# Half of the maxima units of a loop body in pairs on two row halves of the array, around the 32-column group, and one extra unit at the loop's start instead of four

## The chip, the cores and the metric

The kernel runs on the eight cores of one Trainium2 chip. Each core holds the whole sequence of 2048 tokens (rotated, so that its own 256 come first) and writes 256 rows of the output; the cores exchange nothing. The metric is the device time in microseconds of the slowest core, as a median over runs.

## What is computed

A transformer block of the Macaron form on x of 1 x 2048 x 128: half a feed-forward block, multi-head attention with 16 heads of 64, half a feed-forward block again, each behind a layer norm.

```python
x = x + 0.5 * _L0_ffn_ref(_layernorm(x), w_gate, w_up, w_down)
x = x + _L0_attn_ref(_layernorm(x), ...)      # q, k, v of 16 heads, softmax over 2048 keys
x = x + 0.5 * _L0_ffn_ref(_layernorm(x), w_gate, w_up, w_down)
...
    scores = jnp.einsum('bihd,bjhd->bhij', q, k) / scale
    attn = jax.nn.softmax(scores, axis=-1)
    out = jnp.einsum('bhij,bjhd->bihd', attn, v)
```

The softmax subtracts a shift from each query's scores. Any shift near the row's maximum gives the same result, so the kernel may take the maximum from less exact scores than those that it exponentiates.

## The kernel before, in words

Set-up computes the first feed-forward block and the second layer norm for all 2048 tokens, one key matrix that all heads share (KK: its rounded part in rows 0 to 63, the rest in rows 64 to 127), the values (TT), and for each of 8 blocks of 512 columns (two heads times 256 own queries) the projected queries (QQ, the rounded part in both halves of the rows).

The attention loop has 64 steps, eight to a block. A step takes 256 keys. For each step TensorE (PE) computes scores (four matmuls of 512 columns, L1200 and L1201), ScalarE exponentiates them twice, to fp16 (Ph) and to fp32, and GpSimd subtracts the two to get a remainder (Pl). PE then multiplies the values with Ph (products_hi, L1248, all 128 columns of the array) and, later, with Pl, and adds up both (products_lo_and_sums, L1272 and L1275, on four strips of 32 columns, which run side by side). In the text the latter, 32 matmuls for four steps, is **the 32-column group**.

Ahead of a block its shift must be known. For this the 512 queries of a block are multiplied with all 2048 keys once more, in 16 **units** (score_tile, L1024: one matmul of 128 queries by 512 keys with all 128 rows of the array). VectorE (DVE) takes the maximum of each unit (L803). When the 16 units of a block are through, six short DVE instructions (shift_stage) turn the maxima into the shift, two of them behind each of the first three units of the next block (shift_stages_at). Then PE transposes the shift (the job "nm", L995), DVE copies it (L909), and SyncE (SP) sends it by DMA into the rows of QL that the scores of the next block use.

Units, nm, and two more jobs of each block ("sums", L1224, and "out", L1232, which scale a finished block and multiply it with the output matrix) write to two PSUM banks in turn: a job waits until DVE has read the job before the last (job_free). All engines work through their instructions in the order in which they are written.

The loop runs over **bodies** of four steps (DOUBLE_CYCLES, cycles 1, 3, 5, ...). Two bodies make a block: one with the jobs sums and out (cycles 5, 9, 13, ..., a **sums body**) and one with the job nm behind its first scores (cycles 3, 7, 11, ..., a **shift body**, and the place where nm stands its entry). Where the units of a body go is set by UNIT_SLOTS and units_behind: a slot is a place behind one of the body's scores or products, and "remainders" is the place behind the 32-column group, which ends the body. How many units a body has is set by units_of: 26 are done before the loop (AHEAD), then 8 in each body, and CATCH_UP extra ones in its first cycles. So the first two bodies have 10 units, the ten behind them 8, and body 25 has 2. In the last steps (SHARED) DVE takes half of each remainder (L926) from GpSimd.

Of the kernel before, what the change touches and what calls it, by code (L numbers as in the profile page):

```python
# [15 lines left out]
F32 = mybir.dt.float32  # L16
# [46 lines left out]
EARLY = 2  # L63
CATCH_UP = 4
SHIFT_STAGES = 6
# [141 lines left out]
def units_behind(cycle, what):  # L207

    units = units_of_double(cycle)
    room = {"second scores": len(units) > 8, "fourth product": len(units) > 9, "remainders": 2}  # L210
    at = 0
    for slot in UNIT_SLOTS:
        n = int(room.get(slot, 1))
        if slot == what:
            return units[at:at + n]
        at += n


def maxima_behind(cycle, *slots):

    return [("max", unit) for what in slots for unit in units_behind(cycle, what)]


def jobs_of(cycle):

    return (shifts_due(cycle) + maxima_behind(cycle, UNIT_SLOTS[0]) + sums_due(cycle)
            + maxima_behind(cycle, *UNIT_SLOTS[1:8]) + products_due(cycle) + maxima_behind(cycle, UNIT_SLOTS[8]))

# [13 lines left out]
def build(nc, z, wq, wk, wv, fcq_w, fcq_b, fck_w, fck_b, fcv_w, fcv_b, fco_w, fco_b, w_gate, w_up, w_down,  # L242
          out):
    ctx = ExitStack()
    with ctx:
# [9 lines left out]
        XT = sb("XT", [P, SEQ], F32R)  # L255
        XTL = sb("XTL", [P, SEQ], F32R)
        X1T = sb("X1T", [P, SEQ])
        OUT = sb("OUT", [P, OWN_TILES, EMBED])
# [112 lines left out]
        shift_chain = sem("shift_chain")  # L371
        k1_written = sem("k1_written")
        stored = sem("stored")
# [57 lines left out]
        def _(sp):  # L431
# [13 lines left out]
            for what, i in MOVED_STEPS:  # L445
                wait_hi(sp, what, i)
                if what == "K":
                    sp.dma_start(K1[0:DK, tokens(i)].bitcast(F32), KK[0:DK, tokens(i)].bitcast(F32)
                                 ).then_inc(k1_written, 16)
                else:  # L450
                    for a in range(2):
                        sp.dma_start(QQ[half(1 - a), queries_of(i, a)].bitcast(F32),
                                     QQ[half(a), queries_of(i, a)].bitcast(F32)).then_inc(queries_written[i], 16)
# [263 lines left out]
        def _(dve):  # L717
# [233 lines left out]
            for cycle in DOUBLE_CYCLES:  # L951
# [4 lines left out]
                for due in sums_due(cycle):  # L956
                    job(*due)
                for _, unit in maxima_behind(cycle, *UNIT_SLOTS[1:8]):
                    unit_job(unit)
# [5 lines left out]
                for due in products_due(cycle):  # L965
                    job(*due)
                if cycle < LAST_DOUBLE:
                    share(2 * cycle + 2)
# [17 lines left out]
        def _(pe):  # L986
# [33 lines left out]
            def score_tile(full, block_, unit):  # L1020

                chunk, tile = divmod(unit, TPB)
                row = QB * block_ + P * tile
                return nc.tensor.matmul(full, QQ[:, row:row + P], KK[:, tokens(chunk)], start=True, stop=True)  # L1024

            def around(what, i):
# [177 lines left out]

            def job(kind, n):
                index = JOB_INDEX[kind, n]
# [5 lines left out]
                if kind == "max":  # L1212

                    block_, unit = n
                    if unit == 0:
                        pe.wait_ge(queries_written[block_], 16 * 2)
                    last = score_tile(full, block_, unit)
                elif kind == "nm":
# [69 lines left out]
            def find_maxima(cycle, slot):  # L1288

                for due in maxima_behind(cycle, slot):  # L1290
                    job(*due)

            for cycle in DOUBLE_CYCLES[:-1]:
# [15 lines left out]
                products_hi(s + 2)  # L1309
                find_maxima(cycle, "third product")  # L1310
                scores(t + 3)
                find_maxima(cycle, "fourth scores")
                products_hi(s + 3)
                find_maxima(cycle, "fourth product")
                for due in products_due(cycle):
                    job(*due)
                for n in range(4):
# [59 lines left out]
```

## Time and profile before

| | |
|---|---|
| time, median of 3 runs | 243.63 us (241.78 to 243.66) |
| time of the profiled execution | 243.59 us |
| its span on the slowest core, first to last instruction | 241.8 us |
| spans of the eight cores | 239.4 to 241.8 us |
| busy, share of the span: PE, ScalarE, GpSimd, DVE | 96%, 73%, 68%, 66% |
| maxima units (L1024) | 128, mean 495 ns |
| DVE reductions of them (L803) | 128, mean 688 ns |

Lines such as L1024 are lines of the kernel. A PE instruction's time runs from its start to the end of its last result, so neighbours overlap; the distance from start to start says what a place costs. PEld are the weight loads. Where a row ends with a bracket, it says how long the engine was idle before it and what ended that.

### The profile page before, as it was taken

What the parts mean: (1) busy time and instruction counts of PE and PEld (TensorE: products, weight loads), DVE (VectorE), ACT (ScalarE), POOL (GpSimd) and SP (SyncE); (2) the same over time, 40 slices, a digit from 0 to 9 for tenths busy, and PEclk for the clock granted to TensorE, in tenths of its full rate; (3) what the DMA queues carried; (4) which work ended last, traced back from release to release, by engine and by line L of the source; (5) the groups of instructions that cost most, each with busy time, mean ns of one, the idle gap of its engine ahead of it and who ended that gap; (6) DMA issues with size and microseconds to landing.
All of it is one profiled execution on the core that took longest, in us unless ns stands there. A gap on an engine that the chain in (4) does not pass through costs nothing.

```text
span 241.8 us, 4389 instructions; the slowest of 8 cores (239.4 to 241.8 us)
## 1 busy us (share of the span) xinstructions
PE 231.6 (96%) x1573; PEld 153.5 (63%) x1573; DVE 158.7 (66%) x382; ACT 175.8 (73%) x252; POOL 163.3 (68%) x128
## 2 busy tenths in 40 slices
PE   7899999999889999999999999999999999999975
PEld 7879878677555556556665755666565565455474
DVE  1598867998776777557676755776576565353552
ACT  3388988877956779497687948759794886989411
POOL 6436843909797687697958859796795975867010
PEclk9999999999979999999999999999999999999999
DMA  5960001233100000000000000000000000000000
GB/s 124 262 126 4 1 3 43 54 79 67 24 0 0 1 3 0 1 3 1 0 3 0 0 5 0 0 3 1 0 3 1 0 3 0 1 5 0 0 3 23
DMA packets 6926, 5.11 MB, mean 21 GB/s; under 512 B 1127, under 2 KB 6456, under 8 KB 6904
## 3 DMA queue, kind: packets, MB, share of 16 engines
q1 hardware_dynamic: 5960, 4.24, 7.7%
q10 hardware_dynamic: 944, 0.59, 0.9%
q8 instruction: 13, 0.21, 0.4%
q14 instruction: 9, 0.07, 0.1%
HBM read 3.09 MB, written 0.13 MB: 13 GB/s over the span
## 4 chain that ended last, share of the span: by engine, by line
PE 86%; DVE 9%; issue 1%; ACT 1%; DMA 1%; POOLq 0%; POOL 0%; DVEq 0%; ACTq 0%
PE banks L1024 14%; PE banks L1248 12%; PE banks L1272 11%; PE banks L1200 11%; PE banks L1201 10%; PE banks L1016 5%; DVE pm L803 5%; PE banks L1282 4%; PE banks L1088 3%; PE banks L995 3%; PE banks L1232 3%; PE banks L1112 2%; PE banks L1124 2%; DVE Pl L926 1%; PE banks L1140 1%
## 5 line engine op out<-in xcount | busy, mean ns | idle before, releaser
L519 POOL TENSOR_TENSOR Pl<-work,Ph 128x1024 f16<-128x1024 f32 (+1 forms) x63 | 124.1, 1994 | 33.4 <-ACT work L685 33.3
L803 DVE TENSOR_REDUCE pm<-banks 128x1 f32<-128x512 f32 x128 | 85.7, 688 | 27.5 <-PE banks L1024 27.1
L675 ACT ACTIVATE Ph<-banks 128x1024 f16<-128x1024 f32 x64 | 65.7, 1027 | 33.5 <-PE banks L1201 33.4
L685 ACT ACTIVATE work<-banks 128x1024 f32<-128x1024 f32 x63 | 64.7, 1028 | 0.0
L1024 PE MATMUL banks<-KK,QQ 128*128 128x512 f32 x128 | 60.1, 495 | 2.0 <-DVE pm L803 1.4
L1200 PE MATMUL banks<-QQ,KK 128*128 128x512 f32 x128 | 52.1, 407 | 1.3 <-DMA QL<-shift_rows 0.5
L1201 PE MATMUL banks<-QL,K 66*128 66x512 f32 x128 | 50.6, 395 | 0.0
L1248 PE MATMUL banks<-Ph,TT 128*128 128x512 f16 x128 | 39.0, 392 | 0.0
L1024 PEld LDWEIGHTS banks<-KK,QQ 128*128 128x128 f32 x128 | 23.4, 192 | 21.0 <-DVE pm L803 7.7
L1272 PE MATMUL banks<-Pl,TT 128*32 128x512 f16 x256 | 31.0, 381 | 0.0
L1275 PE MATMUL banks<-Pl,ones 128*32 128x512 f16 x128 | 30.9, 381 | 0.0
L1275 PE MATMUL banks<-Ph,ones 128*32 128x512 f16 x128 | 30.9, 381 | 0.0
L1200 PEld LDWEIGHTS banks<-QQ,KK 128*128 128x128 f32 x128 | 24.4, 190 | 9.2 <-issue 2.2
L1201 PEld LDWEIGHTS banks<-QL,K 66*128 66x128 f32 x128 | 24.4, 190 | 5.2
L1272 PEld LDWEIGHTS banks<-Pl,TT 128*32 128x32 f16 x256 | 11.3, 96 | 15.4 <-POOL Pl L519 2.5
L1248 PEld LDWEIGHTS banks<-Ph,TT 128*128 128x128 f16 x128 | 7.9, 100 | 15.9 <-issue 10.6
L926 DVE TENSOR_TENSOR Pl<-work,Ph 128x512 f16<-128x512 f32 x13 | 10.8, 834 | 8.1 <-ACT work L685 8.1
L1282 PE MATMUL banks<-ident 128*128 128x128 f32 x90 | 14.4, 321 | 1.5 <-POOL ident L471 1.5
L884 DVE SCALAR_TENSOR_TENSOR X<-banks,rsum,X 128x128 f32<-128x128 f32 x32 | 9.8, 347 | 7.5 <-PE banks L1232 7.2
L1282 PEld LDWEIGHTS banks<-ident 128*128 128x128 f32 x90 | 13.4, 233 | 2.0 <-POOL ident L471 1.5
L932 DVE COPY fo_u<-banks 64x512 f32<-64x512 f32 x8 | 5.6, 695 | 12.0 <-PE banks L1275 12.0
L1016 PE MATMUL banks<-XT,w_t 128*128 128x512 f32 (+1 forms) x28 | 11.2, 404 | 0.0
(141 smaller groups left out, 292.5 us busy)
## 6 DMA issues: line engine op xcount, KB each, us to landing
X<-in_z SPq DMA_DIRECT2D x4, 256.0 KB, 7.4
QQ<-QQ SPq DMA_DIRECT2D x16, 64.0 KB, 2.0
fo_u<-in_fco_w SPq DMA_DIRECT2D x1, 512.0 KB
K<-KK SPq DMA_DIRECT2D x4, 128.0 KB, 2.2
fq<-in_fcq_w SPq DMA_DIRECT2D x1, 256.0 KB, 4.7
fk<-in_fck_w SPq DMA_DIRECT2D x1, 256.0 KB, 5.1
fv<-in_fcv_w SPq DMA_DIRECT2D x1, 256.0 KB, 5.6
w_int<-in_w_gate ACTq DMA_DIRECT2D x1, 192.0 KB, 4.8
```

What stands on the lines that cost most here:

```text
L519: nc.gpsimd.tensor_tensor(Pl[:, t % RING, part], Pf[:, t % 2, part], Ph[:, t % RING, part], ALU.subtract).then_inc(lo_ready, 1)
L675: nc.scalar.activation(Ph[:, t % RING, :].rearrange("p (k q) -> p k q", k=KPS), scores, ACT.Exp)
L685: nc.scalar.activation(Pf[:, t % 2, :].rearrange("p (k q) -> p k q", k=KPS), scores, ACT.Exp).then_inc(exp_done, 1)
L803: return nc.vector.reduce_max(pm[:, block_ % 2, tile, chunk:chunk + 1], full, AXX)
L1016: last = nc.tensor.matmul(full, w_t[:, w, P * c:P * (c + 1)], x[:, columns], start=part == 0, stop=part == 1)
L1024: return nc.tensor.matmul(full, QQ[:, row:row + P], KK[:, tokens(chunk)], start=True, stop=True)
L1200: nc.tensor.matmul(S[t % 2][:, k, :], KK[:, keys], QQ[:, tokens(g)], start=True, stop=False)
L1201: last = nc.tensor.matmul(S[t % 2][:, k, :], K1[0:SCORE_ROWS, keys], QL[0:SCORE_ROWS, tokens(g)], start=False, stop=True)
L1248: nc.tensor.matmul(UB, TT[:, KPS * js + k, :, :].rearrange("p a d -> p (a d)"), Ph[:, s % RING, QB * k:QB * (k + 1)], start=js == 0 and k ...
L1272: nc.tensor.matmul(UB[rows, :], TT[:, KPS * js + k, 0, rows], lo, start=False, stop=final, skip_group_check=True)
L1275: last = nc.tensor.matmul(SUMB[32 * n:32 * (n + 1), :], ones16[:, :], part, start=first, stop=final)
L1282: nc.tensor.matmul(bank[:, 0:P], ident[:, :], ident[:, :], start=True, stop=True)
```

## The change

Of the eight units of a body, four now use only half of the rows of the array each and are issued as two pairs: half_tile takes rows 0 to 63 with the rounded keys in KK, and rows 64 to 127 with a copy of the rounded keys in K_below, which lies in the storage of XTL (free after the first feed-forward block). One pair stands directly ahead of the 32-column group ("fourth product"), one directly behind it ("remainders"). The other four units stay as they were. The units of "third product" and "fourth scores" fall away, the job out moves from behind the last product to ahead of the last scores, and on DVE the reductions of the pair ahead of the group move behind the additions of out. CATCH_UP goes from 4 to 1, so that the first body has 9 units, each later one 8, and body 25 has 5; with it the steps that DVE shares begin at 54, not at 52. SyncE issues four more DMAs in set-up, which copy the keys into K_below, each after a wait for the end of the first feed-forward block.

```diff
--- before.py
+++ after.py
@@ -61,7 +61,7 @@
 MAX_BANKS = 3
 UNITS_PER_CYCLE = 4
 EARLY = 2
-CATCH_UP = 4
+CATCH_UP = 1
 SHIFT_STAGES = 6
 STAGES_PER_UNIT = 2
 HEAD_COLUMNS = EMBED + 2
@@ -207,7 +207,8 @@
 def units_behind(cycle, what):
 
     units = units_of_double(cycle)
-    room = {"second scores": len(units) > 8, "fourth product": len(units) > 9, "remainders": 2}
+    room = {"second scores": len(units) > 8, "third product": len(units) > 9, "fourth scores": 0,
+            "fourth product": 2, "remainders": 2}
     at = 0
     for slot in UNIT_SLOTS:
         n = int(room.get(slot, 1))
@@ -224,7 +225,7 @@
 def jobs_of(cycle):
 
     return (shifts_due(cycle) + maxima_behind(cycle, UNIT_SLOTS[0]) + sums_due(cycle)
-            + maxima_behind(cycle, *UNIT_SLOTS[1:8]) + products_due(cycle) + maxima_behind(cycle, UNIT_SLOTS[8]))
+            + maxima_behind(cycle, *UNIT_SLOTS[1:6]) + products_due(cycle) + maxima_behind(cycle, *UNIT_SLOTS[6:]))
 
 
 JOBS = [job for cycle in DOUBLE_CYCLES for job in jobs_of(cycle)] + [("out", BLOCKS - 1), ("sums", BLOCKS - 1)]
@@ -254,6 +255,7 @@
         XN = sb("XN", [P, TILES, EMBED])
         XT = sb("XT", [P, SEQ], F32R)
         XTL = sb("XTL", [P, SEQ], F32R)
+        K_below = XTL
         X1T = sb("X1T", [P, SEQ])
         OUT = sb("OUT", [P, OWN_TILES, EMBED])
         stats = sb("stats", [P, TILES, 6])
@@ -447,6 +449,10 @@
                 if what == "K":
                     sp.dma_start(K1[0:DK, tokens(i)].bitcast(F32), KK[0:DK, tokens(i)].bitcast(F32)
                                  ).then_inc(k1_written, 16)
+
+                    sp.wait_ge(h_ready, NTB * HC)
+                    sp.dma_start(K_below[half(1), tokens(i)].bitcast(F32), KK[0:DK, tokens(i)].bitcast(F32)
+                                 ).then_inc(k_below_written, 16)
                 else:
                     for a in range(2):
                         sp.dma_start(QQ[half(1 - a), queries_of(i, a)].bitcast(F32),
@@ -955,7 +961,7 @@
                     unit_job(unit)
                 for due in sums_due(cycle):
                     job(*due)
-                for _, unit in maxima_behind(cycle, *UNIT_SLOTS[1:8]):
+                for _, unit in maxima_behind(cycle, *UNIT_SLOTS[1:6]):
                     unit_job(unit)
                 share(2 * cycle)
                 share(2 * cycle + 1)
@@ -964,6 +970,8 @@
                     share(2 * cycle + 3)
                 for due in products_due(cycle):
                     job(*due)
+                for _, unit in maxima_behind(cycle, *UNIT_SLOTS[6:8]):
+                    unit_job(unit)
                 if cycle < LAST_DOUBLE:
                     share(2 * cycle + 2)
                 if block_ends(cycle + 1):
@@ -1022,6 +1030,16 @@
                 chunk, tile = divmod(unit, TPB)
                 row = QB * block_ + P * tile
                 return nc.tensor.matmul(full, QQ[:, row:row + P], KK[:, tokens(chunk)], start=True, stop=True)
+
+            def half_tile(full, block_, unit, a):
+
+                if a == 1:
+                    pe.wait_ge(k_below_written, 16 * NTB)
+                chunk, tile = divmod(unit, TPB)
+                row = QB * block_ + P * tile
+                keys = (KK, K_below)[a]
+                return nc.tensor.matmul(full, QQ[half(a), row:row + P], keys[half(a), tokens(chunk)], start=True,
+                                        stop=True)
 
             def around(what, i):
                 own = columns_of(what, i)
@@ -1202,7 +1220,7 @@
                                             QL[0:SCORE_ROWS, tokens(g)], start=False, stop=True)
                 last.then_inc(scores_ready, 1)
 
-            def job(kind, n):
+            def job(kind, n, rows=None):
                 index = JOB_INDEX[kind, n]
                 if index >= 2:
                     pe.wait_ge(job_free, index - 1)
@@ -1214,7 +1232,7 @@
                     block_, unit = n
                     if unit == 0:
                         pe.wait_ge(queries_written[block_], 16 * 2)
-                    last = score_tile(full, block_, unit)
+                    last = score_tile(full, block_, unit) if rows is None else half_tile(full, block_, unit, rows)
                 elif kind == "nm":
                     pe.wait_ge(shift_ready, n + 1)
                     last = transpose(full[0:2 * TPB, 0:P], shift_parts[:, :, :].rearrange("p a t -> p (a t)"))
@@ -1287,8 +1305,13 @@
                 around(what, i)
             def find_maxima(cycle, slot):
 
-                for due in maxima_behind(cycle, slot):
-                    job(*due)
+                found = maxima_behind(cycle, slot)
+                if len(found) < 2:
+                    for due in found:
+                        job(*due)
+                else:
+                    for rows, due in enumerate(found):
+                        job(*due, rows=rows)
 
             for cycle in DOUBLE_CYCLES[:-1]:
                 t, s = 2 * cycle, 2 * cycle - 2
@@ -1308,12 +1331,12 @@
                 find_maxima(cycle, "third scores")
                 products_hi(s + 2)
                 find_maxima(cycle, "third product")
+                for due in products_due(cycle):
+                    job(*due)
                 scores(t + 3)
                 find_maxima(cycle, "fourth scores")
                 products_hi(s + 3)
                 find_maxima(cycle, "fourth product")
-                for due in products_due(cycle):
-                    job(*due)
                 for n in range(4):
                     products_lo_and_sums(s + n)
                 find_maxima(cycle, "remainders")
```

On PE, the end of a sums body: before, from the fourth scores to the group (KK,QQ is a unit, Ph,TT a product_hi, GG,fo_u the job out, Pl,TT at 32x512 the group's first):

```order
L1024 MATMUL banks<-KK,QQ 128x512 [waits job_free]
L1200 MATMUL banks<-QQ,KK 128x512 [waits exp_done]
L1201 MATMUL banks<-QL,K 128x512
L1200 MATMUL banks<-QQ,KK 128x512
L1201 MATMUL banks<-QL,K 128x512
L1024 MATMUL banks<-KK,QQ 128x512 [waits job_free]
L1248 MATMUL banks<-Ph,TT 128x512 [waits exp_done]
L1248 MATMUL banks<-Ph,TT 128x512
L1232 MATMUL banks<-GG,fo_u 128x128 [waits u_copied,job_free]
L1232 MATMUL banks<-GG,fo_u 128x128 x3
L1272 MATMUL banks<-Pl,TT 32x512 [waits sums_copied,lo_ready]
```

and after the change, from the job out on:

```order
L1250 MATMUL banks<-GG,fo_u 128x128 [waits u_copied,job_free]
L1250 MATMUL banks<-GG,fo_u 128x128 x3
L1218 MATMUL banks<-QQ,KK 128x512 [waits exp_done]
L1219 MATMUL banks<-QL,K 128x512
L1218 MATMUL banks<-QQ,KK 128x512
L1219 MATMUL banks<-QL,K 128x512
L1266 MATMUL banks<-Ph,TT 128x512 [waits exp_done]
L1266 MATMUL banks<-Ph,TT 128x512
L1041 MATMUL banks<-KK,QQ 128x512 [waits job_free]
L1041 MATMUL banks<-XTL,QQ 128x512 [waits k_below_written,queries_written3,job_free]
L1290 MATMUL banks<-Pl,TT 32x512 [waits sums_copied,lo_ready]
```

The job out has moved ahead of the scores, the units behind scores and third product are gone, and two units (L1041, one of them on the copied keys) stand between the last products and the group.

On PE, from the end of the group in a sums body to the first unit of the shift body behind it (ident,shift_parts is nm), before:

```order
L1272 MATMUL banks<-Pl,TT 32x512 x2
L1275 MATMUL banks<-Ph,ones 32x512
L1275 MATMUL banks<-Pl,ones 32x512
L1024 MATMUL banks<-KK,QQ 128x512 [waits job_free] x2
L1200 MATMUL banks<-QQ,KK 128x512 [waits exp_done]
L1201 MATMUL banks<-QL,K 128x512
L1200 MATMUL banks<-QQ,KK 128x512
L1201 MATMUL banks<-QL,K 128x512
L995 MATMUL banks<-ident,shift_parts 8x128 [waits shift_ready,job_free]
L1024 MATMUL banks<-KK,QQ 128x512 [waits job_free]
```

and after the change:

```order
L1290 MATMUL banks<-Pl,TT 32x512 x2
L1293 MATMUL banks<-Ph,ones 32x512
L1293 MATMUL banks<-Pl,ones 32x512
L1041 MATMUL banks<-KK,QQ 128x512 [waits job_free]
L1041 MATMUL banks<-XTL,QQ 128x512 [waits k_below_written,job_free]
L1218 MATMUL banks<-QQ,KK 128x512 [waits exp_done]
L1219 MATMUL banks<-QL,K 128x512
L1218 MATMUL banks<-QQ,KK 128x512
L1219 MATMUL banks<-QL,K 128x512
L1003 MATMUL banks<-ident,shift_parts 8x128 [waits shift_ready,job_free]
L1032 MATMUL banks<-KK,QQ 128x512 [waits job_free]
```

Nothing has changed places here: the two units behind the group have become a pair.

On DVE, the same stretch, from the additions of out (X<-banks,rsum,X) or ahead of them to the copy of nm (shift_rows), before (the reductions into tops, shift and shift_parts are the six stages):

```order
L771 TENSOR_REDUCE tops<-pm 128x4
L766 TENSOR_REDUCE tops<-tops 128x4
L803 TENSOR_REDUCE pm<-banks 128x1
L766 TENSOR_REDUCE shift<-tops 128x4
L779 TENSOR_REDUCE shift<-shift 128x4
L803 TENSOR_REDUCE pm<-banks 128x1
L782 TENSOR_REDUCE shift_parts<-shift 128x4
L766 TENSOR_REDUCE shift_parts<-shift 128x4
L803 TENSOR_REDUCE pm<-banks 128x1
L884 SCALAR_TENSOR_TENSOR X<-banks,rsum,X 128x128 x4
L803 TENSOR_REDUCE pm<-banks 128x1 x2
L909 COPY shift_rows<-banks 8x128
```

and after the change:

```order
L890 SCALAR_TENSOR_TENSOR X<-banks,rsum,X 128x128 x4
L809 TENSOR_REDUCE pm<-banks 128x1 x2
L777 TENSOR_REDUCE tops<-pm 128x4
L772 TENSOR_REDUCE tops<-tops 128x4
L809 TENSOR_REDUCE pm<-banks 128x1
L772 TENSOR_REDUCE shift<-tops 128x4
L785 TENSOR_REDUCE shift<-shift 128x4
L809 TENSOR_REDUCE pm<-banks 128x1
L788 TENSOR_REDUCE shift_parts<-shift 128x4
L772 TENSOR_REDUCE shift_parts<-shift 128x4
L915 COPY shift_rows<-banks 8x128
L809 TENSOR_REDUCE pm<-banks 128x1 x6
```

The six stages, two behind each of three units, stood ahead of the additions of out; now they stand behind them, the last four among the two units that follow the group, directly ahead of the copy of nm.

## Rows read from the trace of the kernel before

**Rows 1.** The page, part 1: busy time, share, instructions of each engine.

```profile
PE 231.6 (96%) x1573; PEld 153.5 (63%) x1573; DVE 158.7 (66%) x382; ACT 175.8 (73%) x252; POOL 163.3 (68%) x128
```

**Rows 2.** View of the cores: span, mean granted TensorE clock; die 1 undisturbed.

```profile
core 0: 241.8 us, clock 0.993
...
die 1 (median of its cores): 240.1 us, clock 1.000
```

**Rows 3.** View by stretches, a sums body: length, then busy us (PE, PEld, DVE, ACT, POOL).

```profile
130.59:141.55 10.96, 10.96 (x78) 6.99 (x76) 7.85 (x22) 7.69 (x9) 9.48 (x5) 1.00 0.00 0
```

**Rows 4.** Timeline, PE, sums body into shift body: start us, us, instructions.

```profile
140.66 0.38 PE L1272 MATMUL banks<-Pl,TT 128*32 128x512 f16 x2
...
140.98 0.73 PE L1024 MATMUL banks<-KK,QQ 128*128 128x512 f32 x2
141.55 0.39 PE L1200 MATMUL banks<-QQ,KK 128*128 128x512 f32 x1
...
142.48 0.27 PE L995 MATMUL banks<-ident,shift_parts 128*8 128x128 f32 x1
142.86 0.50 PE L1024 MATMUL banks<-KK,QQ 128*128 128x512 f32 x1
143.20 0.40 PE L1200 MATMUL banks<-QQ,KK 128*128 128x512 f32 x1
```

**Rows 5.** Timeline, PE, from all columns into the 32-column group.

```profile
148.50 0.60 PE L1248 MATMUL banks<-Ph,TT 128*128 128x512 f16 x2
149.04 0.39 PE L1272 MATMUL banks<-Pl,TT 128*32 128x512 f16 x2
```

**Rows 6.** Timeline, PE, row halves in set-up, a unit between them.

```profile
57.03 1.16 PE L1167 MATMUL banks<-fo_u,fvT 64*128 64x128 f32 x16
58.13 0.50 PE L1024 MATMUL banks<-KK,QQ 128*128 128x512 f32 x1
58.56 0.38 PE L1167 MATMUL banks<-fo_u,fvT 64*128 64x128 f32 x2
```

**Rows 7.** Timeline, PE and then DVE, shift body into sums body.

```profile
129.69 0.38 PE L1272 MATMUL banks<-Pl,TT 128*32 128x512 f16 x2
...
131.60 0.50 PE L1024 MATMUL banks<-KK,QQ 128*128 128x512 f32 x1
...
130.86 1.29 DVE L803 TENSOR_REDUCE pm<-banks 128x1 f32<-128x512 f32 x2
```

**Rows 8.** Timeline, DVE, the first shift entry: start us, us, instructions.

```profile
78.15 0.69 DVE L803 TENSOR_REDUCE pm<-banks 128x1 f32<-128x512 f32 x1 [1.12 <-PE banks L1024]
78.76 0.15 DVE L782 TENSOR_REDUCE shift_parts<-shift 128x4 fp32r<-128x4 f32 x1
78.94 0.16 DVE L766 TENSOR_REDUCE shift_parts<-shift 128x4 f32<-128x8 f32 x1
79.02 0.68 DVE L803 TENSOR_REDUCE pm<-banks 128x1 f32<-128x512 f32 x1
```

**Rows 9.** Timeline, PE, the same entry.

```profile
77.61 0.73 PE L1024 MATMUL banks<-KK,QQ 128*128 128x512 f32 x2
...
79.25 0.27 PE L995 MATMUL banks<-ident,shift_parts 128*8 128x128 f32 x1
79.75 0.50 PE L1024 MATMUL banks<-KK,QQ 128*128 128x512 f32 x1 [0.24 <-DVE pm L803]
```

**Rows 10.** Timeline, DVE and then PE, the last shift, cycles 25 to 27.

```profile
202.09 2.27 DVE L926 TENSOR_TENSOR Pl<-work,Ph 128x512 f16<-128x512 f32 x2
204.28 0.27 DVE L909 COPY shift_rows<-banks 8x128 f32<-8x128 f32 x1
...
203.71 0.28 PE L995 MATMUL banks<-ident,shift_parts 128*8 128x128 f32 x1
...
206.35 0.51 PE L1200 MATMUL banks<-QQ,KK 128*128 128x512 f32 x1 [0.54 <-DMA QL<-shift_rows]
```

**Rows 11.** The page, part 6: issues, KB each, us to landing.

```profile
K<-KK SPq DMA_DIRECT2D x4, 128.0 KB, 2.2
```

More of the change, by code:

```diff
@@ L371, in build @@
         shift_chain = sem("shift_chain")
-        k1_written = sem("k1_written")
+        k1_written, k_below_written = sem("k1_written"), sem("k_below_written")
         stored = sem("stored")
```

## The prediction, made before the changed kernel ran

> **What bounds the kernel now.** I read four views in this order. The page's busy line says who can be the bound at all: TensorE (PE) is busy for 96% of the span, no other engine over 73% [rows 1]. The view of the cores says which execution this is: the slowest core ran at clock 0.993 and took 241.8 us, the undisturbed die 240.1 at clock 1.000 [rows 2]. The view by stretches says that the share is no average over unlike stages: in a steady body of the attention loop PE is busy for all of its 10.96 us [rows 3]. The reader should take from it that a PE slot removed here is worth its length, and a PE wait added here costs its length. Last, the timelines give the price of a slot and show what the vector engine (DVE) decides at a body's edge.
>
> A slot of 512 columns costs 0.23 us: four score products take from 141.55 to 142.48 [rows 4]. I call the start of the first of the two units behind the 32-column group P; in these rows P is 140.98.
>
> **What a change of array shape costs.** The group's last slot starts at 140.66 and P is 0.32 later, 0.09 more than a slot; from P the two units need 0.57 instead of 0.47, 0.10 more, since their first weights load in the open [rows 4]. Into the group the two products before it need 0.54, not 0.46 [rows 5]. A single unit between two stretches of row halves needs 0.43 (58.13 to 58.56), its slot and 0.20 [rows 6]. So a change of shape costs about 0.1 for the empty array and 0.1 more for the fp32 weights behind it. The sixteen set-up products on row halves take 1.10 from 57.03 to 58.13 with one entry and one exit in it, 0.07 each [rows 6]; two halves evidently run side by side. They have 128 columns; no row shows a pair with 512. I take 0.43 for a pair with both its changes, as for the unit between. The bounds are nothing gained by pairing (two slots, 0.66) and changes that cost nothing (0.23).
>
> The Trainium skill (TensorE: Matmul & The Clock Gate, Measured speedup vs the span model) gives 3.07 times for four row tiles of 512 columns. By that factor a pair's slot would be an estimated 0.23 x 4 / 3.07 = 0.30 us, and twelve pairs of 0.07 more would put the sum 0.8 us higher; no run here shows it.
>
> **The parts, in us.**
>
> *Inside the bodies.* A standard body had six units among the scores and products and two behind the group; now it has four, a pair ahead of the group and a pair behind it. Two slots go (-0.47) and a pair with its changes comes (+0.43): -0.03. In a sums body the eight out products now stand ahead of fp32 scores, not ahead of the group, so that fp32 weights load behind short products: +0.10 by the exposed load above (0 to 0.20), thus +0.07. Five bodies of each: +0.2. Body 1 had eight such units and keeps five: -0.70 + 0.43 = -0.27. Body 3 goes from eight to four: -0.50. Together -0.6.
>
> *Entry of a sums body (six times).* Today the first unit starts 1.91 after the group's last slot (129.69 to 131.60), and what it waits for is DVE, whose copy of the sums comes ahead of the reduction that empties its bank: 130.86 plus 0.69 [rows 7]. That does not move. With the pair PE could be there after 0.32 + 0.43 + 1.03 (four scores, 0.10 of weights) = 1.78. So the dearer pair costs nothing here; without this cover it would cost 0.10 an entry.
>
> *Entry of a shift body (six times): where the time goes.* The maximum of a block becomes its shift in six short DVE stages, two behind each of three units. The transpose nm, on PE behind the body's first scores, needs all six. With four extra units these three stood in the middle of the body before. With one extra unit the first stands in the pair ahead of the group and the other two are the pair behind it, so nm waits for two reductions and four stages that can begin only when the pair is done. The nearest rows are the first such entry of today, where one unit with two stages is already behind the group [rows 8, 9]: P is 77.61; the reduction starts at 78.15 (P+0.54); the next one 0.87 later (79.02), with the two stages between; the stages end at 79.10, 0.95 after the first start; nm starts at 79.25, 0.15 later. Today nm came at P+1.64 there. After the change: 0.54 + 0.87 + 0.95 + 0.15 = P+2.51. PE would be ready at 0.43 + 1.03 = P+1.46, so it stands for 1.05.
>
> Not all of that is lost, because DVE held the unit behind nm today. In a steady entry nm stands at P+1.50, that unit at P+1.88 and the next scores at P+2.22 [rows 4]. Afterwards its bank is long free, and the scores follow nm by a unit's 0.23, 0.10 of weights and an estimated 0.11 for nm itself (a quarter of a slot would be 0.06, the whole of today's stretch 0.72): P+2.95. The price is 0.73, five times 3.65. At the first entry today's scores stand at P+2.14+0.34 = P+2.48, and the price is 0.47. Sum +4.1. Queued behind nm are only PE's own later instructions; ScalarE has its first scores and works on through the wait. The shift's rows are copied and sent by DMA next; from the end of that copy (204.55) to the product that it releases (206.35) are 1.80 [rows 10]. With nm at P+2.51, a copy of 0.28 at most 0.38 behind it, they land by P+4.97. The product that needs them stands ten slots behind the scores above, P+5.2. So nothing more is late.
>
> *The last bodies.* Body 25 has five units, not two: +0.70. The two halves of remainders that DVE took at 202.09 go to GpSimd, and the copy of the last shift (204.28), which stood behind them, can start 0.33 behind nm (203.71): 0.24 earlier, while PE waits 0.54 for its DMA now [rows 10]. +0.5 (0.2 to 0.7).
>
> *SyncE.* Four more DMAs like the copies of K (128 KB, 2.2 us to landing [rows 11]) are issued in set-up, among the query copies. They are hidden by the units that set-up still has to do; were every query copy behind one late by its landing, the start would slip by up to 2.2. I take 0.
>
> Sum: -0.6 + 0 + 4.1 + 0.5 = +4.0. The profiled execution took 243.59, 1.8 of it outside the span, so 247.6; the median of the runs, 243.63, is the same for this purpose. Its own range, from the bounds of nm (-0.9 to +1.7), of the out products (0.5 either way) and of the end (-0.3 to +0.2), is 245.9 to 250.0.
>
> **The rivals.**
>
> *Changes of shape are free* (ends not slower). Weights of a pair load behind the products before it, and the array need not empty. Twelve pairs ahead of the group save 0.2 each, and at six shift entries P and the first reduction come 0.1 earlier each: -2.4 - 1.2, 244.0, no change that can be told. It decides as soon as a pair ahead of the group and the next slot are 0.25 apart and not 0.43. Against it: 0.32, 0.54 and 0.43 at all three kinds of change [rows 4 to 6]. The Trainium skill (TensorE: Matmul & The Clock Gate, Step-by-step: what each phase is for) says that weights are pulled ahead of matmuls in flight if they go to the background buffer, which would be this rival; its page TensorEngine Tiling (Key Properties) says that a change of tiling mode drains the engine. The trace agrees with the second, by these rows.
>
> *Pairs run one after the other.* 0.23 more for twelve pairs ahead of the group (+2.8); behind it DVE hides it at shift entries, and 0.1 shows at each of six sums entries (+0.7): 251.1. The set-up rows speak against it, at a quarter of the columns.
>
> *The clock does not fall.* The slowest core lost 241.8 - 240.1 = 1.7 to its low clock [rows 2], and one of the three runs, 241.78, is lower by that much. If the median run of the changed kernel has no such core: 245.9.
>
> *The new wait makes it fall again.* PE stands still for 1.05 at six places; one fall at the same price: 249.3. Against it: the cores of the undisturbed die kept 1.000 through the same loop, with its waits at the loop's start [rows 2].
>
> **How the numbers follow.** Chances: forecast 0.57, free changes 0.12, one after the other 0.08, no fall 0.15, another fall 0.08. The time is the forecast's, 247.6. The range 244.0 to 250.2 leaves out the serial pairs and about half of the free changes with what lies below. One per cent, about what a measurement of this kernel can tell from no change, is 2.4 us: 241.2 to 246.1. Faster needs free changes and a missing fall together: 0.06. The same: the rest of these two: 0.22. Slower: 0.72.
>
> **What would show it.** In the trace of the changed kernel: nm about 2.5 us behind the pair that follows the group, its wait put down to the DVE stages at six places and together some 6 us; pair members a few ns apart in start; 0.43 from a pair to the next slot; sums entries unchanged at 1.9. I am wrong if nm follows the scores without a gap (then the stages were in time, and the sum is -0.1), if a pair takes over 0.5, or if PE's waits appear at the set-up's units, where SyncE would be the cause.

## The result, and the profile after

The changed kernel takes **246.81 us** (median of 4 runs, 246.73 to 246.84) against 243.64 for the kernel before (241.78 to 243.86): ratio 1.0146, 95% interval 1.0097 to 1.0196 (ratios are of the means, here and below). It is slower by 3.2 us; 247.6 was forecast. In most executions of all these kernels, not in each, some core loses about 1.7 us to a stretch of low clock in the loop's first body (on core 7 of the changed kernel 3.4 us from 68.75 on), so that a median with few runs can stand on either side of it; where that matters I compare the lengths of the bodies behind it.

The page of the changed kernel: busy line, clock slices, the new DMAs.

```profile
PE 230.7 (94%) x1573; PEld 147.5 (60%) x1573; DVE 155.9 (64%) x380; ACT 177.2 (72%) x252; POOL 165.7 (68%) x128
...
PEclk9999999999979999999999999999999999999999
...
XTL<-KK SPq DMA_DIRECT2D x4, 128.0 KB, 2.4
```

Beside [rows 1]: PE has the same 1573 instructions, is busy for 0.9 us less, and the span is 3.1 us longer. So the time went into standing still. The clock line (tenths of full speed in slices of 6.1 us) shows one low slice, the twelfth, part of which was at the lower of the two levels, 1.2 GHz, and none behind it.

View of the cores, the changed kernel: span, mean granted clock.

```profile
core 7: 244.9 us, clock 0.993
die 0 (median of its cores): 242.4 us, clock 1.000
```

Beside [rows 2]: the undisturbed cores went from 240.1 to 242.4, the ones with the low slice from 241.8 to 244.9. Both kinds grew; the growth is not in the clock.

View by stretches, the changed kernel, a sums body and the shift body behind it (length, then busy us of PE, PEld, DVE, ACT, POOL).

```profile
130.50:141.50 11.00, 11.00 (x83) 6.46 (x76) 7.70 (x17) 8.25 (x9) 8.99 (x6) 1.00 0.00 0
141.50:152.00 10.50, 9.66 (x73) 5.26 (x65) 6.09 (x14) 7.66 (x8) 8.02 (x4) 1.00 0.01 2
```

The sums body is still all PE, as in [rows 3]. The shift body has 0.84 us in which PE does nothing. Timeline of PE at the two entries, the changed kernel: sums entry first, then shift entry (start us, us, instructions).

```profile
130.50 0.38 PE L1290 MATMUL banks<-Pl,TT 128*32 128x512 f16 x2
...
132.41 0.50 PE L1032 MATMUL banks<-KK,QQ 128*128 128x512 f32 x1
132.75 0.39 PE L1218 MATMUL banks<-QQ,KK 128*128 128x512 f32 x1
...
141.49 0.38 PE L1290 MATMUL banks<-Pl,TT 128*32 128x512 f16 x2
...
141.81 0.49 PE L1041 MATMUL banks<-KK,QQ 64*128 64x512 f32 x1
141.81 0.49 PE L1041 MATMUL banks<-XTL,QQ 64*128 64x512 f32 x1
142.24 0.50 PE L1218 MATMUL banks<-QQ,KK 128*128 128x512 f32 x1
...
143.06 0.40 PE L1219 MATMUL banks<-QL,K 66*128 66x512 f32 x1
144.29 0.27 PE L1003 MATMUL banks<-ident,shift_parts 128*8 128x128 f32 x1 [0.84 <-DVE shift_parts L772]
144.32 0.48 PE L1032 MATMUL banks<-KK,QQ 128*128 128x512 f32 x1
144.63 0.40 PE L1218 MATMUL banks<-QQ,KK 128*128 128x512 f32 x1
```

P is now 141.81. The pair's members start together and the scores follow 0.43 later. nm (144.29) is at P+2.48, where it was at P+1.50 in [rows 4], and the next scores are at P+2.82, where they were at P+2.22. The sums entry is as in [rows 7]: 1.91 from the group's last slot to the first unit.

Timeline of DVE at the same shift entry.

```profile
142.34 0.69 DVE L809 TENSOR_REDUCE pm<-banks 128x1 f32<-128x512 f32 x1 [0.71 <-PE banks L1041]
...
143.21 0.68 DVE L809 TENSOR_REDUCE pm<-banks 128x1 f32<-128x512 f32 x1
...
143.98 0.16 DVE L772 TENSOR_REDUCE shift_parts<-shift 128x4 f32<-128x8 f32 x1
```

The view of waits, the changed kernel (total us, times, longest).

```profile
PE banks L1003 <- DVE shift_parts L772: 5.0, 6, 0.8
```

DVE works off reduction, two stages, reduction, two stages, and nm starts 0.15 after the last stage. This wait, which the kernel before does not have, stands six times in the trace. The view counts it from the end of the last product; from slot to slot PE stands still for 0.99 each time (143.06 to 144.29, less a slot of 0.24), six in all.

### The profile page after: what moved, and what is told of

Same layout as the page of the kernel before. It is cut to its first block, busy times and chain, and to the rows that moved or that the text cites. A ratio compares the mean times of both kernels' runs of the same rounds, so it can differ in the third digit from the quotient of the medians.

```text
span 244.9 us, 4403 instructions; the slowest of 8 cores (242.1 to 244.9 us)
## 1 busy us (share of the span) xinstructions
PE 230.7 (94%) x1573; PEld 147.5 (60%) x1573; DVE 155.9 (64%) x380; ACT 177.2 (72%) x252; POOL 165.7 (68%) x128
## 4 chain that ended last, share of the span: by engine, by line
PE 86%; DVE 9%; issue 1%; ACT 1%; DMA 1%; POOLq 0%; POOL 0%; DVEq 0%; ACTq 0%
PE banks L1290 12%; PE banks L1266 12%; PE banks L1218 11%; PE banks L1219 10%; PE banks L1032 8%; PE banks L1024 5%; DVE pm L809 5%; PE banks L1041 4%; PE banks L1300 4%; PE banks L1003 4%; PE banks L1106 3%; PE banks L1250 3%; PE banks L1130 2%; PE banks L1142 2%; PE banks L1158 1%
## 5 line engine op out<-in xcount | busy, mean ns | idle before, releaser
L525 POOL TENSOR_TENSOR Pl<-work,Ph 128x1024 f16<-128x1024 f32 (+1 forms) x63 | 126.7, 2025 | 34.2 <-ACT work L691 33.3
L1218 PE MATMUL banks<-QQ,KK 128*128 128x512 f32 x128 | 55.0, 430 | 1.1 <-DVE QL L876 0.6
L1032 PE MATMUL banks<-KK,QQ 128*128 128x512 f32 x80 | 39.5, 512 | 1.2 <-DVE pm L809 1.2
L1032 PEld LDWEIGHTS banks<-KK,QQ 128*128 128x128 f32 x80 | 15.3, 194 | 11.2 <-DVE pm L809 4.8
L932 DVE TENSOR_TENSOR Pl<-work,Ph 128x512 f16<-128x512 f32 x11 | 8.5, 774 | 8.3 <-ACT work L691 8.2
L1041 PE MATMUL banks<-XTL,QQ 64*128 64x512 f32 x24 | 11.8, 492 | 0.0
L1041 PE MATMUL banks<-KK,QQ 64*128 64x512 f32 x24 | 11.8, 492 | 0.0
```

The costliest lines, as they stand in the source:

```text
L525: nc.gpsimd.tensor_tensor(Pl[:, t % RING, part], Pf[:, t % 2, part], Ph[:, t % RING, part], ALU.subtract).then_inc(lo_ready, 1)
L1041: return nc.tensor.matmul(full, QQ[half(a), row:row + P], keys[half(a), tokens(chunk)], start=True, stop=True)
L1218: nc.tensor.matmul(S[t % 2][:, k, :], KK[:, keys], QQ[:, tokens(g)], start=True, stop=False)
```

## Experiments

Theory: the loss is the chain on DVE at the shift entries, and it came with the smaller lead of the maxima (one extra unit), not with the pairs. Rivals: the pairs cost it; or the change of shape ahead of the group.

**Which half of the change.** The change, with four extra units again:

```diff
-CATCH_UP = 1
+CATCH_UP = 4
```

> The changed kernel with four extra units at the loop's start again; the pairs and their places stay. Theory (the shift is late: nm waits for two reductions and four stages behind the group): the units that carry the stages go back into the middle of a sums body, nm follows its scores without a wait, a shift body takes 9.9 us again and not 10.5, and the time is that of the kernel before, 243.5 (243.0 to 244.0). Rival (the pairs and their changes of array shape cost more than they save): the time stays near 246.8.

Measured: 243.45 us (241.68 to 243.72), ratio to before 0.9984 (0.9951 to 1.0016). Shift bodies take 9.85 to 9.87, before 9.90, with the change 10.46 to 10.50. Its timeline of PE at a shift entry:

```profile
140.99 0.49 PE L1041 MATMUL banks<-XTL,QQ 64*128 64x512 f32 x1
...
142.47 0.28 PE L1003 MATMUL banks<-ident,shift_parts 128*8 128x128 f32 x1
142.86 0.50 PE L1032 MATMUL banks<-KK,QQ 128*128 128x512 f32 x1
```

nm stands at P+1.48 with no wait. The pairs stay, the loss is gone.

The other half alone, the kernel before with one extra unit:

```diff
-CATCH_UP = 4
+CATCH_UP = 1
```

> The kernel before with one extra unit at the loop's start, not four; no pairs, all units on all rows and in the old places. Theory: the two units behind the group now carry the last four stages here too, nm comes 2.5 us behind the first of them and not 1.5, a shift body takes about 10.5 us; with fewer units in the first two bodies and three more in the last one the time is 247.1 (246.4 to 247.8). Rival (the pairs are the cause): no different from before, 243.6.

Measured: 247.02 us (245.51 to 247.19), ratio 1.0128 (1.0076 to 1.0181); shift bodies 10.51 to 10.53. Its timeline of PE:

```profile
142.10 0.73 PE L1024 MATMUL banks<-KK,QQ 128*128 128x512 f32 x2
...
144.59 0.27 PE L995 MATMUL banks<-ident,shift_parts 128*8 128x128 f32 x1 [0.81 <-DVE shift_parts L766]
```

nm at P+2.49, without a single pair. The one number in CATCH_UP makes the whole loss.

**Whether it is the chain behind the last units.** The change, with all six stages behind the first of their three units (they belong to the first three units of the next block; the first of these is the second member of the pair ahead of the group, the other two are the pair behind it):

```diff
-STAGES_PER_UNIT = 2
+STAGES_PER_UNIT = 6
```

> The changed kernel with all six shift stages behind the first unit of the next block (STAGES_PER_UNIT 6), which stands in the pair ahead of the group. Theory: the stages run on DVE while PE works on the group, nm finds them done, a shift body takes 9.9 to 10.0 us; the time is 243.6 (243.2 to 244.2). Rival (pairs): 246.8. A third possibility, that DVE is then late with the reductions of the pair behind the group, would leave 0.1 to 0.2 us at each of six entries: up to 244.8.

Measured: 243.12 us (241.54 to 243.26), ratio 0.9985 (0.9957 to 1.0013); a little under the 243.2 to 244.2 expected; shift bodies 9.86 to 9.89. The same lead, the same units, the same stages, but none of them behind a reduction of the pair that follows the group. Its timeline of DVE:

```profile
140.48 0.16 DVE L772 TENSOR_REDUCE shift_parts<-shift 128x4 f32<-128x8 f32 x1
140.58 1.29 DVE L809 TENSOR_REDUCE pm<-banks 128x1 f32<-128x512 f32 x2
141.91 0.28 DVE L915 COPY shift_rows<-banks 8x128 f32<-8x128 f32 x1
```

The stages end at 140.64; nm starts at 141.53, when PE has its scores behind it. So it was the place of the stages and not their work: the lead of four units had only hidden that place.

**What pairing is worth.** The change, its four units around the group on all rows, in the same places:

```diff
                     for rows, due in enumerate(found):
-                        job(*due, rows=rows)
+                        job(*due)
```

> The changed kernel with all units on all rows of the array: the four units around the group keep their places and their order, but each is a full matmul, so there are no pairs and two changes of shape fewer in each body. Theory (a pair with its two changes costs 0.42 us, two full units 0.47): ahead of the group twelve bodies become 0.05 us longer, behind it nothing changes, because nm waits for DVE and the entry of a sums body does too: 247.4 (246.8 to 247.8). Rival (running side by side is worth a whole slot, the changes of shape cost next to nothing): 0.23 us more for each of 24 pairs, 252.

Measured: 245.55 us (245.25 to 247.2), ratio 1.0103 (1.0055 to 1.0151). The median is below the change's, but the low clock is in one run of these four, and in all four of the change. That one, the profiled 247.2, is what compares with 246.81: +0.4, where +0.6 was expected and the rival had +5. By the bodies the pair is worth 0.01 to 0.07 in a shift body (10.51 to 10.53, with it 10.46 to 10.50) and nothing in a sums body (10.98 to 11.01). Timeline of PE ahead of a group, first with whole units and then the change's:

```profile
139.30 0.61 PE L1266 MATMUL banks<-Ph,TT 128*128 128x512 f16 x2
139.56 0.81 PE L1032 MATMUL banks<-KK,QQ 128*128 128x512 f32 x2
140.29 0.39 PE L1290 MATMUL banks<-Pl,TT 128*32 128x512 f16 x2
...
139.00 0.61 PE L1266 MATMUL banks<-Ph,TT 128*128 128x512 f16 x2
139.53 0.49 PE L1041 MATMUL banks<-KK,QQ 64*128 64x512 f32 x1
...
139.97 0.39 PE L1290 MATMUL banks<-Pl,TT 128*32 128x512 f16 x2
```

From the start of the two products to the group are 0.99 with whole units and 0.97 with a pair. The slots alone (0.22 for a product, 0.23 for a unit or a pair) would be 0.90 and 0.67. So the one change of shape behind the whole units costs 0.09, the two of a pair 0.30, and that takes back nearly all of the slot that the pair saves. Pairing gains next to nothing here.

The change, with both members of a pair on rows 0 to 63:

```diff
-                        job(*due, rows=rows)
+                        job(*due, rows=0)
```

> The changed kernel, with both units of a pair on rows 0 to 63, so that they can't run side by side; everything else is as in the change (the copied keys are not read, the same maxima come out of it). If the two members of a pair run side by side in the changed kernel, then this costs a slot of 0.23 us more for each of twelve pairs ahead of the group (+2.8) and up to 0.23 at the pairs behind it, where a wait for DVE hides some of it (+0.7): about 250.2 us, ratio to the changed kernel's 246.8 about 1.014. Rival: the starts of the members lie a few ns apart in the trace, but the array works them off one after the other anyway, and the change costs no more like this: 246.8 us.

Measured: 250.06 us (249.42 to 250.09), ratio to before 1.0273 (1.0241 to 1.0306), 3.25 over the change. Its timeline of PE:

```profile
141.53 0.73 PE L1041 MATMUL banks<-KK,QQ 64*128 64x512 f32 x2
142.19 0.39 PE L1290 MATMUL banks<-Pl,TT 128*32 128x512 f16 x2
```

0.66 for two members in a row, 0.43 for the pair behind the group above (141.81 to 142.24) and 0.44 ahead of it: the members of 512 columns do run side by side.

**What the entries still hold.** At a sums entry the copy of the sums stands on DVE ahead of the reduction that empties the first unit's bank; at a shift entry the unit behind nm waits for the second of the two units behind the group. The kernel before, with one unit there and the other behind the second scores:

```diff
-    room = {"second scores": len(units) > 8, "fourth product": len(units) > 9, "remainders": 2}
+    room = {"second scores": 1, "fourth product": len(units) > 8, "remainders": 1 + (len(units) > 9)}
```

> The kernel before, with one unit behind the 32-column group instead of two; the other goes behind the body's second scores. No pairs, four extra units as before, the number of slots is the same. My theory is that an entry costs what the chain on DVE costs: unit, reduction, bank free again, next unit or nm. With two units behind the group, the entry of a sums body takes 1.91 us from the group's last slot to the first unit behind the scores, where PE alone would be there after 0.32 + 0.33 + 1.03 = 1.68 us, and a shift entry has about 0.3 us of DVE wait at the unit behind nm. With one unit there both waits should be gone: about 0.2 us at each of six sums entries and 0.3 at each of six shift entries, 3 us together, so about 240.6 us. Rival: PE is busy at 96 per cent with the same slots, DVE's work is the same, and the wait only moves to the unit behind the second scores: 243.6 us, as before.

Measured: 241.7 us (240.08 to 242.0), ratio 0.992 (0.989 to 0.9951): 1.95 us of the 3 expected. Shift bodies are 9.54, 0.36 shorter, a little over the 0.3 expected; four of the five sums bodies are 10.89 to 10.91, only 0.07 shorter, where 0.2 was expected, and the first, which still has two units ahead of its entry, is 0.33 longer (11.30). Its timeline of PE behind the second scores of a sums body:

```profile
151.47 0.50 PE L1024 MATMUL banks<-KK,QQ 128*128 128x512 f32 x1
151.82 0.61 PE L1248 MATMUL banks<-Ph,TT 128*128 128x512 f16 x2
```

The wait at the entry went, but the moved unit stands behind the four small matmuls of the job sums and takes 0.35 there, not a slot of 0.23: the gain was given back at the new place.

The third experiment, with the copy moved on DVE instead:

```diff
+                behind = maxima_behind(cycle, UNIT_SLOTS[8])
+                for _, unit in behind[:1]:
+                    unit_job(unit)
                 if block_ends(cycle + 1):
                     copy_sums((cycle + 1) // CPB - 1)
-                for _, unit in maxima_behind(cycle, UNIT_SLOTS[8]):
+                for _, unit in behind[1:]:
                     unit_job(unit)
```

> The run with all six stages of the shift at once (243.1 us), and with DVE's copy of the sums, at the end of a shift body, moved from ahead of the two reductions of the pair behind the group to between them. My theory says that the entry of a sums body is set by DVE: the copy stands ahead of the reduction that empties the first unit's bank, so the first unit comes 1.90 us after the group's last slot. With the copy behind the first reduction PE should be there after 1.78 us, which its own work sets: 0.12 us at each of six entries, 0.7 us, so about 242.4 us. Rival: what holds that unit is not the copy but PE's own scores and weights, or the next reduction is late in its place: 243.1 us, no change.

Measured: 241.79 us (240.14 to 241.86), ratio to before 0.9924 (0.9897 to 0.9951), 1.3 under the third experiment; 0.7 was expected. Sums bodies are 10.75 to 10.79, 0.24 shorter. Its timeline of PE at a sums entry, then the weight load (PEld) of that unit here and in the changed kernel:

```profile
130.20 0.41 PE L1035 MATMUL banks<-KK,QQ 128*128 128x512 f32 x1
130.44 0.39 PE L1221 MATMUL banks<-QQ,KK 128*128 128x512 f32 x1
...
129.99 0.19 PEld L1035 LDWEIGHTS banks<-KK,QQ 128*128 128x128 f32 x1
...
132.41 0.19 PEld L1032 LDWEIGHTS banks<-KK,QQ 128*128 128x128 f32 x1 [0.39 <-DVE pm L809]
```

The unit starts 1.79 after the group's last slot, as expected, and then takes 0.24, where it took 0.34 with its wait (132.41 to 132.75 above). The expectation left out that half. Here the unit's weights start to load 0.21 ahead of it, while the scores run; in the changed kernel they wait for the bank with the unit, start together with it (132.41) and load in the open.

The same move alone, in the kernel before:

> The kernel before, with only the order of DVE changed at the end of a shift body: the copy of the sums between the two reductions of the units behind the group, not ahead of them. If the entry of a sums body is set by this copy in the kernel before as well (1.90 us from the group's last slot to the first unit), then the unit comes at 1.81, when PE has its scores behind it, and the unit's weights load behind scores in flight, which gives up to 0.1 more: 0.1 to 0.2 for each of six entries, 0.6 to 1.2 us, so about 242.7 us. Rival: PE's own work sets the entry there, and the copy costs nothing: 243.6 us.

Measured: 242.42 us (240.36 to 242.8), and 242.1 (241.71 to 243.85) for the kernel before beside it, ratio 0.997 (0.9932 to 1.0008). The medians can't be compared, since the low clock is in one of them and not in the other. With it the runs take 242.4 to 242.8, against 243.74 to 243.85; without it 240.36 to 241.75, against 241.71 to 242.1: about 1 us less either way, where 0.6 to 1.2 was expected. The bodies agree: 10.78 to 10.81 for each of five sums bodies, against 10.97 to 10.99, 0.19 less. Its timeline of PE, the group's last slot and the first unit:

```profile
129.59 0.38 PE L1275 MATMUL banks<-Pl,TT 128*32 128x512 f16 x2
...
131.41 0.40 PE L1027 MATMUL banks<-KK,QQ 128*128 128x512 f32 x1
```

The unit starts after 1.82, as expected. With the pair it was 1.79: with the copy out of the way the pair is no dearer than two whole units.

Last, the experiment with the moved copy, and in shift bodies the unit behind nm moved behind the second scores:

```diff
-    room = {"second scores": len(units) > 8, "third product": len(units) > 9, "fourth scores": 0,
+    shift = len(units) == 8 and len(shifts_due(cycle)) > 0
+    room = {"first scores": not shift, "second scores": shift or len(units) > 8, "third product": len(units) > 9, "fourth scores": 0,
```

> The run with the copy between the pair's reductions (241.8 us), and in the shift bodies the unit behind nm moved behind the second scores. In that run nm comes 1.79 us after the group's last slot, but the unit behind it 0.39 later, since DVE has not yet emptied the bank of the pair's second member; the next scores come at 2.52. My theory: with that unit out of the way the scores follow nm by some 0.15, at 1.94; the unit then finds its bank empty and costs a slot and exposed weights, 0.23 to 0.34. So 0.25 to 0.35 us less for each of five or six shift bodies, 1.3 to 2.1 in all: about 240.1 us. Rival: what the unit waited for, nm's copy and the reductions on DVE, is then late for the next unit, and the wait only moves: 241.8 us.

Measured: **238.56 us** (237.73 to 239.53), ratio 0.9826 (0.9765 to 0.9887), the fastest here; 240.1 was expected. The low clock is in two of its four runs: with it they take 239.32 and 239.53, against 243.74 to 243.85 for the kernel before beside it, without it 237.73 and 237.79, against 241.71 to 242.1, so 4.2 to 4.3 less either way. Its view by stretches, a sums body and a shift body:

```profile
127.19:137.94 10.75, 10.75 (x83) 6.54 (x76) 7.67 (x17) 8.24 (x9) 9.58 (x6) 1.00 0.00 0
137.94:147.42 9.48, 9.48 (x70) 5.31 (x65) 6.30 (x14) 7.44 (x8) 7.32 (x4) 1.00 0.01 2
```

and its timeline of PE at a shift entry:

```profile
139.73 0.28 PE L1007 MATMUL banks<-ident,shift_parts 128*8 128x128 f32 x1
139.76 0.47 PE L1222 MATMUL banks<-QQ,KK 128*128 128x512 f32 x1
140.07 0.40 PE L1223 MATMUL banks<-QL,K 66*128 66x512 f32 x1
...
140.78 0.39 PE L1036 MATMUL banks<-KK,QQ 128*128 128x512 f32 x1
141.02 0.61 PE L1270 MATMUL banks<-Ph,TT 128*128 128x512 f16 x2
```

PE is busy for all of the shift body, nm's scores follow at once, and the unit takes 0.24 at its new place. A shift body is 0.38 shorter than with the copy moved alone (9.87), a little over the 0.25 to 0.35 expected.

## Why the prediction was right, point by point

The forecast was 247.6 and the median is 246.81, inside the narrower range as well. By the prediction's own parts, from the start of one group's last slot to that of the next, core 7 after against core 0 before, in us:

| part | predicted | measured |
|---|---|---|
| to the end of body 1, with set-up | -0.27 | -0.19 (77.30 to 77.11) |
| body 3, with its entry | -0.03 | -0.15 (10.62 to 10.47) |
| five sums bodies | +0.35 | +0.08 (+0.02 each) |
| five shift bodies | +3.50 | +2.91 (+0.58 each) |
| body 25 | +0.70 | +0.75 (10.04 to 10.79) |
| body 27 | -0.24 | -0.03 (8.53 to 8.50) |
| behind it, to the last group | 0 | +0.08 |
| sum | +4.0 | +3.45 |

Behind the last group the changed kernel is 0.3 shorter, which makes 3.1 of span. The first row mixes two things. From the loop's first product on QL to the end of body 1 the cores without low clock take 13.87 to 13.89 now and 14.14 to 14.20 before, which bears out the -0.27. When that product starts differs from core to core, from 60.9 to 61.8 before and from 60.4 to 61.7 after; the undisturbed cores of the changed kernel are the early ones here, so that they grew by 2.3 only, though the bodies behind grew alike on all cores. Why they are early stays open.

*Entry of a shift body: right in mechanism, its size 0.13 too high.* The chain on DVE was right in each link: first reduction at P+0.53 (predicted 0.54), the next 0.87 later (0.87), last stage ended 0.93 after that (0.95), nm 0.15 behind (0.15), so nm at P+2.48 (2.51). What failed is the term for what stands behind nm: a unit's 0.23, 0.10 of weights and 0.11 for nm, 0.44 in all. Measured it is 0.34 (144.29 to 144.63): the unit starts 0.03 behind nm and takes 0.31. nm and exposed weights are no two prices. The scores come at P+2.82, the price is 0.60 and not 0.73, and at the first entry 0.35 and not 0.47.

*Changes of shape: right.* 0.43 was taken for a pair with both its changes. Measured are 0.43 from the pair to the scores and 0.44 to the group; into the pair the two products need 0.53 (139.00 to 139.53), of which two slots are 0.44, thus 0.09 for the change. The first rival, that these are free, would have needed 0.25; it falls. That the members run side by side was taken from set-up rows with a quarter of the columns and holds: pairs one after the other were priced at 251.1, and with both members on one half of the rows it is 250.06.

*Inside the bodies: the exposed load behind out was not there.* 0.10 was put down for fp32 weights behind the short products of out. In the trace of the changed kernel it is 0.35 from the start of the last of them (137.92) to that of the second score product (138.28), and the two slots alone would be 0.34 (0.11 + 0.23). So sums bodies grew by 0.02 and not by 0.07.

*Entry of a sums body: right, but for the price that it put under the cover.* 1.91 before, 1.91 after, and the two experiments that moved DVE's copy show that the copy set it. But the pair is not dearer there. The prediction has 1.78 for PE with the pair and 0.10 less with two whole units; by its own rows the latter need 0.32 + 0.57 + 0.93 = 1.82, and with the copy moved away 1.79 and 1.82 are measured.

*The last bodies: half right.* nm's product came 0.2 earlier, as said, but body 27 did not shorten. Timelines of PE and then ScalarE there, the changed kernel:

```profile
207.10 0.28 PE L1003 MATMUL banks<-ident,shift_parts 128*8 128x128 f32 x1
...
209.55 0.51 PE L1218 MATMUL banks<-QQ,KK 128*128 128x512 f32 x1 [0.35 <-DMA QL<-shift_rows]
...
211.13 0.50 PE L1218 MATMUL banks<-QQ,KK 128*128 128x512 f32 x1
...
210.03 1.05 ACT L691 ACTIVATE work<-banks 128x1024 f32<-128x1024 f32 x1
```

and the same in the kernel before:

```profile
207.73 0.51 PE L1200 MATMUL banks<-QQ,KK 128*128 128x512 f32 x1
...
206.63 1.05 ACT L685 ACTIVATE work<-banks 128x1024 f32<-128x1024 f32 x1
```

From nm to the product that waits for its DMA are 2.45 us, 2.64 in [rows 10]. The next scores (211.13) start when ScalarE's second exponential (210.03 and 1.05) is done, 5.39 after the start of the group's last slot (205.74); in the kernel before it is 5.39 too (202.34 to 207.73), and there too ScalarE is done 0.05 ahead of them. The step that failed is *while PE waits 0.54 for its DMA now*: the wait for ScalarE behind it takes back what is gained on the DMA.

*SyncE: right.* The copies land after 2.4 us and the loop's first group ends no later.

*The rivals on the clock.* All four runs lie within 0.11 us, and the profiled one has the low slice: the clock did fall as before. That it fell in all four is partly luck: with the units on all rows it fell in one run of four, and a median without it would have been some 1.7 lower. It did not fall again: PE stood still for some 0.99 from slot to slot at six entries, and the clock row shows full slices there.

## What to carry to other kernels

Before a lead is cut down, follow what the lead was hiding: here six short stages that were free in mid-body cost 0.6 us a block as soon as they stood between the last reductions and the transpose that needs them. Put a serial chain ahead of the bulk work of its engine, not spread behind it. And where the bound engine looks full, look at the first instruction behind each change of stage: there, moving the stages, one copy and one unit gained 1.7% with the same work, where pairing half of the units gained nothing that can be told.

## What the runs showed that I had not expected

- A wait for a bank costs more than its length: the unit at a sums entry takes 0.34 us when it had to wait and 0.24 when it had not, so removing a wait of 0.12 gave 0.24 a body.
- A 128-column fp32 transpose between fp32 matmuls of 512 columns costs 0.03 from its own start to the next one's and 0.08 more in that next one, together 0.11, both where it had waited (144.29 to 144.63) and where it had not (139.73 to 140.07).
- Two half units in a pair and two whole units come out within 0.07 us a body (0.97 and 0.99 from the products to the group): with 512 columns, and one pair at a time between other shapes, the two changes of shape eat what the pairing gains.
